# Stacking the last attention's first queries with selection products instead of a trip through memory

## The edit

The stack of half 12 no longer goes through memory; that of half 13 does, as before. A table of ones and zeros, sel_rows, is loaded into a part of phi that is free by then. For each of the eight pairs of heads, TensorE multiplies it with the three parts of the queries: part 0 goes to rows 0 to 63, part 1 to rows 64 to 111, and part 2 is added on rows 0 to 63, where its block of 16 (the fourth) has zeros so far. For this PARTS is reordered, in the stacks of all halves, keys and queries. Two pairs of heads fill one of the two PSUM slots (four banks); ScalarE copies slots 0 and 2, VectorE slots 1 and 3, as bf16 into the stack. The first score product waits for all four copies. The copies take rows 0 to 111 and leave the row of ones.

```diff
-PARTS = [(0, 0), (0, 1), (1, 0), (1, 1), (0, 2), (2, 0), (1, 2)]
+PARTS = [(0, 0), (0, 1), (0, 2), (2, 0), (1, 0), (1, 1), (1, 2)]
...
         if q == 12:
+            keys += [("qs", i) for i in range(4)]
...
+        sel_rows = phi_flat[:, 768:768 + 448].bitcast(BF16).rearrange("p (a c) -> p a c", a=8)
...
-        STACKS = {("k", 1): 0, ("k", 3): 1, 4: 2, 5: 3, 12: 4, 13: 5}
-        Q_STACK = {4: 0, 5: 1, 12: 2, 13: 3}
-        LAST_STACK = {("k", 3): ("k", 1), 4: ("k", 3), 5: 4, 12: 5, 13: 12}
+        STACKS = {("k", 1): 0, ("k", 3): 1, 4: 2, 5: 3, 13: 4}
+        Q_STACK = {4: 0, 5: 1, 13: 2}
+        LAST_STACK = {("k", 3): ("k", 1), 4: ("k", 3), 5: 4, 13: 5}
...
             sp.wait_ge(am_ready, 2)
+            load("sel_rows", sel_rows.bitcast(U16), t["sel_rows"])
             load("pair_sel", pair_sel.bitcast(U16), t["pair_sel"])
-            stack_queries(12)
             stack_queries(13)
...
+            def spread_queries():
+                pe.wait_ge(loaded["sel_rows"], 16)
+                for i in range(4):
+                    wait_s_free(pe, "qs", i)
+                    for part, rows, blocks in ((0, slice(0, 64), slice(48, 112)), (1, slice(64, 112), slice(48, 96)),
+                                               (2, slice(0, 64), slice(0, 64))):
+                        pe.wait_ge(split12, part + 1)
+                        for c in range(2):
+                            a = 2 * i + c
+                            last = mm(slot("qs", i)[rows, 2 * c:2 * c + 2, :].rearrange("p g c -> p (g c)"),
+                                      sel_rows[:, a, blocks], parts[:, part, :],
+                                      start=part < 2, stop=part > 0, skip_group_check=True)
+                    last.then_inc(s_full[S_USE["qs", i][0]], 1)
...
                 if n == 0:
-                    wait_stacked(pe, q)
+                    if q == 12:
+                        spread_queries()
+                        for i in range(4):
+                            wait_s_read(pe, "qs", i)
+                    else:
+                        wait_stacked(pe, q)
...
             def maxima3(q, n):
                 tt, u = n // 4, n % 4
+                if q == 12 and n == 0:
+                    for i in (1, 3):
+                        wait_s_full(dve, "qs", i)
+                        copy(qs[0][0:112, 2 * i:2 * i + 2, :].rearrange("p a c -> p (a c)"),
+                             slot("qs", i)[0:112, :, :].rearrange("p g c -> p (g c)")).then_inc(
+                            s_free[S_USE["qs", i][0]], 1)
...
+                        if q == 13:
+                            wait_s_full(dve, "qs", 3)
...
             def run_attn3(events):
                 for what, q, n in events:
+                    if what == "score_max" and (q, n) == (12, 0):
+                        for i in (0, 2):
+                            wait_s_full(act, "qs", i)
+                            copy(qs[0][0:112, 2 * i:2 * i + 2, :].rearrange("p a c -> p (a c)"),
+                                 slot("qs", i)[0:112, :, :].rearrange("p g c -> p (g c)")).then_inc(
+                                s_free[S_USE["qs", i][0]], 1)
...
+    sel_rows = (np.eye(128).reshape(128, 8, 1, 16) * np.array([0, 0, 0, 1, 1, 1, 0])[:, None] * 0x3F80).astype(
+        np.uint16).reshape(128, 8, 112)
```

More of the change, by code:

```diff
@@ L495, in build @@
         LOADS = ["const", "ctxT", "x", "wk0_0", "wq0_0", "wk0_4", "wq0_4", "wv0T", "wo0", "cols", "wide", "rows", "routerT", "w_exp0",
-                 "masks1", "masks3", "sel0", "sq", "phi", "u1", "v1", "u2", "v2b", "pair_sel", "gate3T", "w1T", "w3T",
+                 "masks1", "masks3", "sel0", "sel_rows", "sq", "phi", "u1", "v1", "u2", "v2b", "pair_sel", "gate3T", "w1T", "w3T",
                  "w2T", "b2_exp"]
@@ L535, in build @@
         quad_done = sem("quad_done")
+        split12 = sem("split12")
         nm_ready = sem("nm_ready")
@@ L1590, in project @@
                     free_t(v.tensor_scalar(qT[:, :], t_bank(key)[:, :], bias, dim ** -0.5, ALU.add, ALU.mult), key)
-                    if q in STACKS:
+                    if q == 12 or q in STACKS:
+                        done = split12 if q == 12 else split
+                        first = 0 if q == 12 else 3 * STACKS[q]
                         wait_t_read(dve, key)
                         for saved in parts_saved:
-                            dve.wait_ge(saved, 16 * STACKS[q])
-                        v.tensor_copy(parts[:, 0, :], qT[:, :]).then_inc(split, 1)
-                        dve.wait_ge(split, 3 * STACKS[q] + 1)
+                            dve.wait_ge(saved, 16 * STACKS[13 if q == 12 else q])
+                        if q == 13:
+                            wait_s_full(dve, "qs", 3)
+                        v.tensor_copy(parts[:, 0, :], qT[:, :]).then_inc(done, 1)
+                        dve.wait_ge(done, first + 1)
                         link(v.tensor_tensor(left[:, :], qT[:, :], parts[:, 0, :], ALU.subtract))
[L1599 to L1602, removed]
+                        v.tensor_copy(parts[:, 1, :], left[:, :]).then_inc(done, 1)
+                        dve.wait_ge(done, first + 2)
+                        v.tensor_tensor(parts[:, 2, :], left[:, :], parts[:, 1, :], ALU.subtract).then_inc(done, 1)
                 elif k in ("moe0", "moe3"):
@@ L2140 @@
         np.arange(KP) < SK, B)[None, None, :] * 0x3F80).astype(np.uint16).reshape(6, 16 * B * KP)
+    sel_rows = (np.eye(128).reshape(128, 8, 1, 16) * np.array([0, 0, 0, 1, 1, 1, 0])[:, None] * 0x3F80).astype(
+        np.uint16).reshape(128, 8, 112)
     arrays = {
-        "const": const, "head_rows": head_rows, "sel0": sel0, "pair_sel": pair_sel, "ctxT": ctx_pad,
+        "const": const, "sel_rows": sel_rows, "head_rows": head_rows, "sel0": sel0, "pair_sel": pair_sel, "ctxT": ctx_pad,
         "x": i["x"].reshape(B * S, D),
```

## What the kernel has to compute

```python
q = _split_heads(hidden_states @ q_w.T + q_b)
k = _split_heads(context @ k_w.T + k_b)
v = _split_heads(context @ v_w.T + v_b)
scores = jnp.einsum('bhqd,bhkd->bhqk', q, k) / jnp.sqrt(jnp.float32(HD))
scores = jnp.where(mask, -jnp.inf, scores)
probs = jax.nn.softmax(scores, axis=-1)
ctx = jnp.einsum('bhqk,bhkd->bhqd', probs, v)
```

## Where the time went without the edit

| | us |
|---|---|
| median of 3 runs | 585.85 |
| lowest and highest | 580.42, 587.21 |
| the profiled execution's own time | 584.34 |
| its span | 582.4 |
| TensorE busy | 423.6 (73%) |
| VectorE busy | 277.8 (48%) |
| ScalarE busy | 202.5 (35%) |
| chain: stores of the parts to the scratch | 3% |
| chain: loads of the query stacks from it | 2% |

### Its profile

One profiled execution on the slowest core, in us unless ns is written; L12 is line 12 of the kernel. 1 busy time (PEld: TensorE's weight loads), 2 busy tenths in 40 slices (PEclk: granted clock), 3 DMA queues, 4 the chain that ended last, 5 costly groups with the idle time before them and its releaser, 6 DMA issues.

```text
span 582.4 us, 5449 instructions
## 1 busy us (share of the span) xinstructions
PE 423.6 (73%) x1740; PEld 222.5 (38%) x1740; DVE 277.8 (48%) x674; ACT 202.5 (35%) x644; POOL 55.3 (10%) x52
## 2 busy tenths in 40 slices
PE   3968876998996556775789948512549878586796
PEld 3668864554442234443443325311111122232332
DVE  2453437337656467565422244364665334345243
ACT  1547634241000288784743321000003454131211
POOL 4034471110000000000000010010000000000000
PEclk9989989999998785866685775555555989597889
DMA  8940000220004358330000000004040000000000
GB/s 285 344 117 1 0 2 0 56 62 0 1 0 90 122 159 194 88 87 1 1 1 1 0 0 1 0 7 83 7 92 3 2 4 1 0 0 0 19 1 18
DMA packets 31942, 26.91 MB, mean 46 GB/s; under 512 B 2434, under 2 KB 30291, under 8 KB 31780
## 3 DMA queue, kind: packets, MB, share of 16 engines
q1 hardware_dynamic: 30296, 25.75, 16.6%
q10 hardware_dynamic: 1618, 0.82, 0.5%
HBM read 23.86 MB, written 2.58 MB: 45 GB/s over the span
## 4 chain that ended last, share of the span: by engine, by line
PE 54%; DVE 17%; ACT 11%; issue 8%; DMA 6%; POOL 2%; SPq 1%; POOLq 0%; DVEq 0%; ACTq 0%
PE psO L1055 9%; ACT probs L1851 6%; PE psS L1080 5%; PE psO L1097 3%; DMA parts_scratch<-parts 3%; PE psT L846 3%; PE psS L1043 2%; PE psO L863 2%; PE psS L823 2%; DVE xn L1364 2%; POOL rstd L2078 2%; PE psT L1183 2%; ACT pT L1738 2%; DMA early<-parts_scratch 2%; PE psS L940 2%
## 5 line engine op out<-in xcount | busy, mean ns | idle before, releaser
L1851 ACT ACTIVATE probs<-scores_sb,negmax 128x154 f32<-128x154 f32 x136 | 61.3, 559 | 59.3 <-DVE negmax L1394 50.6
L1055 PE MATMUL psO<-pT,experts 128*128 128x512 f32 x128 | 63.2, 623 | 0.0
L1549 DVE TENSOR_TENSOR pT<-psS,xnT 128x1024 f32<-128x1024 f32 x32 | 38.6, 1223 | 31.6 <-PE psS L1043 28.6
L2078 POOL TENSOR_TENSOR rstd<-vareps,expo 128x4 f32<-128x4 f32 x16 | 16.1, 1008 | 370.3 <-DVE vareps L1359 370.3
L846 PE MATMUL psT<-const,probs 128*128 128x128 f32 x192 | 39.2, 339 | 4.6 <-ACT pT L1738 4.3
L1080 PE MATMUL psS<-xnT,experts 128*128 128x512 f32 x72 | 37.4, 650 | 0.0
L940 PE MATMUL psS<-keyed,early 113*128 113x308 bf16 x64 | 19.6, 424 | 23.8 <-DMA early<-parts_scratch 14.9
L1435 DVE TENSOR_REDUCE negmax<-psS 128x4 f32<-128x616 f32 x32 | 24.2, 795 | 25.8 <-PE psS L940 25.2
L1738 ACT ACTIVATE xnT<-psT 128x512 f32<-128x512 f32 x16 | 9.6, 600 | 77.3 <-PE psT L1157 77.3
L846 PEld LDWEIGHTS psT<-const,probs 128*128 128x128 f32 x192 | 31.9, 214 | 8.3 <-ACT pT L1738 7.7
L1055 PEld LDWEIGHTS psO<-pT,experts 128*128 128x128 f32 x128 | 24.6, 198 | 22.5 <-issue 19.4
(11 more groups left out here) (256 smaller groups left out, 722.7 us busy)
## 6 DMA issues: line engine op xcount, KB each, us to landing
bias<-in_fside SPq DMA_DIRECT2D x8, 1232.0 KB, 7.5
early<-parts_scratch SPq DMA_DIRECT2D x28, 128.0 KB, 4.0
experts<-in_w_exp SPq DMA_DIRECT2D x1, 2048.0 KB, 11.3
parts_scratch<-parts SPq DMA_DIRECT2D x12, 128.0 KB, 2.3
sq<-in_sq SPq DMA_DIRECT2D x1, 704.0 KB, 12.6
phi<-in_phi SPq DMA_DIRECT2D x1, 616.0 KB, 11.6
experts<-in_w1T SPq DMA_DIRECT2D x1, 576.0 KB, 4.1
experts<-in_w3T SPq DMA_DIRECT2D x1, 576.0 KB, 5.1
```

Of the source, the lines that this page charges most:

```text
L1055: last = mm(psO[:, :], w_exp0[:, e, :], weighed[n % 4][:, i, :], start=e == 0, stop=e == E0 - 1)
L1549: v.tensor_tensor(weighed[n % 4], src, xnT[q % 2][:, :].unsqueeze(1).broadcast_to([128, 2, HT]), ALU.mult).then_inc(s_free[S_USE[q, n][0]], 1)
L1851: last = a(probs[:, ring, :, g], src[:, g, 0:SK], ACT.Exp, bias=negmax[:, ring, g:g + 1], accum_out=totals[:, g:g + 1])
L2078: g.tensor_tensor(rstd[:, :], vareps[:, :], expo[:, :], ALU.pow).then_inc(rstd_ready, 1)
```

## Measured

Change in run time: -0.6%.

| | before | after |
|---|---|---|
| median, us | 585.41 (20 runs) | 581.02 (20 runs) |
| lowest and highest | 580.42, 588.39 | 578.53, 586.34 |
| ratio, 95% interval | | 0.994 (0.9917 to 0.9963) |
| span of the profiled execution | 582.4 | 577.6 |
| its mean granted clock | 0.794 | 0.814 |

The kernel is faster by 0.6%: 0.006 x 585.4 is 3.5 us, and the interval reaches from 2.2 to 4.9 us. It is far under 2%. The medians lie 4.4 us apart and the means 3.3 us (584.83 and 581.53); what follows goes by the ratio.

What follows compares the result with a forecast made beforehand. Transfers were taken to bound the kernel where the change acts. Serial products (1.7 us later), overlapping ones (1.1 us earlier) and a clock rise (1 to 3 us off) averaged about 0.5 us less: 585.3 us, range 581.0 to 588.5.

Steps and rivals of the forecast that it cites:

- No change within 2%: Whole kernel: 585.3 us, chance 0.96 for within 2%, 0.02 each for faster or slower by over 2%.
- What bounds this stage is the round trip: First half's queries to first score product: one store and one load end the chain at 410.1 us, every compute engine waiting.
- Strictly serial products: First half's selection products one behind the other, 2.8 us a slot: last copy ends at 411.8 us, 1.7 us later than before.
- The overlapping case: Selection products writing different column groups overlap, four products' time instead of six: last copy ends at 409.0 us, 1.1 us earlier.
- the three slots behind the first: Selection products of the last three of four slots: 1.9 us each if overlapping, 2.8 us each if serial.
- the price of one product: One full-width selection product of 512 bf16 columns at clock 0.50: 1.86 / 4 = 0.465 us.
- VectorE's last copy at 1.25 us: End of the first half's new path: copy of 1024 columns, 1.25 us, estimated from a 616-column reduction of 0.77 us.
- A rise of the clock: TensorE dense for ten microseconds in the selection products: a rise here would take 1 to 3 us off the products behind.
- Everything later shifts as a block: All work behind the first half's first score product moves by whatever the path gains or loses.

Runs made afterwards that it cites:

- one product in six: The change with only the last of each slot's six products, all copies and waits kept, scores not the reference's: 580.52 us, ratio 0.9937.

## Review

### Why the prediction was right, and which of its terms were too small

The main cause of the outcome is the shorter way to the first half's score products. With the selection products and PSUM copies they start 8.95 us after the queries are cast to bf16, in two profiles of two. With the trip through memory they started 11.25 us after it in the kernel before, and 11.21 and 10.64 us in two kernels with the same trip, so the gain of path is 2.3 us, or some tenths less where the trip is quick. All that follows shifts by it. Two runs show it from both sides. The change with two idle copies more on VectorE, which put the start back to 11.48 us and left all products and every other edit in place, took 585.86 us, against 584.95 for the kernel before on the same chip (ratio 1.0012, interval 0.9984 to 1.0039); the change itself, when it was run again, came to a ratio of 0.9937 (0.991 to 0.9964). The gain was gone; 0.4 us of it went with the clock, which had fallen back by the time the delayed score products began. The kernel before with the same 24 products added beside the kept trip, whose start stayed at 11.21 us, took 585.13 us (ratio 1.0007, 0.9975 to 1.0039): no gain either. And with the stack left out entirely, the start at 2.40 us, the kernel took 575.79 us (ratio 0.9878, 0.9838 to 0.9919).

- **No change within 2%, the time between 581.0 and 588.5 us: right, but the size was missed.** The time was 581.02 us, ratio 0.994 (0.9917 to 0.9963). The forecast was 0.5 us of gain and the measured gain is 3.5 us (2.2 to 4.9). That the median fell 0.02 us inside the lower edge is luck: the change run again had a median of 580.63 us, below it.
- **What bounds this stage is the round trip, 11.2 us from cast to score, and TensorE waits at a clock of 0.50: right.** VectorE, which was said to wait too, had 1.8 us of work in the ten from 400 to 410 us.
- **Strictly serial products would make it 1.7 us slower: this case didn't occur, and giving it weight pulled the mean up.** The products for rows 0 to 63 (64 columns) and those for rows 64 to 111 (48 columns) overlapped. The last slot, all at the higher clock, shows it: each of its products is 0.38 us long, and those on the same columns start 0.22 us apart. Six in line would take 5 x 0.22 + 0.38 = 1.5 us and four 3 x 0.22 + 0.38 = 1.0 us; the six took 1.05 us. The Trainium skill's page "TensorEngine Tiling (Array Packing)", section "Key Properties", says that different tiles can run loads and matmuls in parallel; the trace agrees, for blocks of 64 and 48 columns side by side.
- **The overlapping case, 1.1 us earlier than before: too small; 2.3 us were measured.** The term that was mis-sized is the three slots behind the first, said to take 1.9 us each, 5.6 us in all. They took 3.86 us, from the start of ScalarE's first copy at 403.24 to that of VectorE's last at 407.10 us. Part of it is the price of one product: 0.465 us was a run of four divided by four, with the last one's end in it, while such products start 0.43 us apart. The larger part, about 1.8 us, is the clock, which the term took as 0.50 for all four slots: twelve products in fours at 0.43 us would have been 5.1 us, and they took 3.86 - 0.52 = 3.34 us without the wait told next. TensorE was busy from 400.3 us on, with short gaps, its clock rose from 0.50 to 1.00 (1.2 to 2.4 GHz) at about 404.2 us, inside the products, and the last slot took 1.05 us. The Trainium skill's page "TensorE: Matmul & The Clock Gate", section "What's actually happening", has the throttled clock as the default and activity as what releases it; the trace agrees, as the rise came behind 3.9 us of nearly unbroken products, where before, with TensorE idle, there was none.
- **The wait for a PSUM slot: put at nothing, and it cost 0.52 us.** Two slots serve four fillings, so the last one's products waited for VectorE's copy of the second, from 405.49 to 406.01 us. At 1.9 us a slot the copy of 1.2 us would have been done in time; once products are quicker than copies, the copies set the pace. With one product in six, products and copies took turns, and the path was 7.17 us long, only 1.8 us shorter than with all of them.
- **VectorE's last copy at 1.25 us, estimated from a reduction of 616 columns: right.** It took 1.23 us. The estimate left out the hand-over of 0.36 us from the copy's end to the first score product. In sum: the first slot was filled 3.50 us after the cast (3.25 forecast), three slots took 3.86 (5.6), the copy 1.23 (1.25) and the hand-over 0.36 (0), which is 8.95 us (10.1).
- **A rise of the clock takes 1 to 3 us off the products behind: too large for what the change surely does.** In both profiles of the change the stretch from the first half's first score product to the second half's cast took 15.36 us instead of 15.89, which is 0.5 us. In the dense stretch of the second half, from its first score product to the next layer norm, the first profile of the change took 31.7 us and the second 33.5, and before it was 33.4: that gain belongs to one execution. A real one is to be had there: with 11 idle products in the waits right ahead of it, the kernel before took that stretch in 30.6 us and 582.28 us in all (ratio 0.9964, 0.9934 to 0.9995).
- **Everything later shifts as a block: right within the intervals.** With the stack left out, 8.85 us less of path gave 7.1 us (4.7 to 9.5).

The path and the score stretch together account for 2.3 + 0.5 = 2.8 us, inside the interval of 2.2 to 4.9. Whether the remaining 0.7 us to the estimate of 3.5 is more than its uncertainty stays open. So does whether the products raise the share of executions in which the clock rises early in the dense stretch. The mean granted clock over all executions gives no sign of it. It was 0.8026 with the change (32 executions) and 0.7961 before (35), a difference of 0.0065, and the 6.8 us at full clock from 404.2 us on are worth 3.4 / 580 = 0.006 of it. An early rise in the dense stretch, some 7 us more at full clock, would be worth as much again in each execution that has it; with an uncertainty of 0.001 for each mean, the runs can't exclude one in a quarter of them.

### What to carry to other kernels

Where every engine waits for a store to memory and the load behind it, a rearrangement of rows by selection products is priced against the wait from the last piece of data to the first consumer, here (counted from the first cast) 11.25 us against 8.95 us; count the copies out of PSUM and the turns of product and copy on two slots, not the products alone. Test such a gain by putting its time back with idle work, which leaves every other edit in place; look at what the added wait does to the clock, as it fell here before the work behind the wait began. And where TensorE waits idle just ahead of a dense stretch, filler products can be worth something of their own: here 2.1 us (0.3 to 3.9), against 3.5 us (2.2 to 4.9) for the change.

### What the runs showed of the hardware

The granted clock took only two levels in these stretches, 0.50 and 1.00, and it answered to products whose results nobody reads: with them beside the kept trip it averaged 0.84 over 400 to 410 us, where before it was 0.50. One kernel's executions spread over some 9 us (578.07 to 587.38 for the one with the products beside the trip), and the dense stretch alone took 31.7 or 33.5 us in two profiles of the same kernel, according to when the clock rose in it. The trip of the second half's stack through memory, the same instructions each time, took 10.0 to 11.6 us from cast to score over the eight profiles. Products on different columns of TensorE did not keep to the order of the program: by the start times, the second slot's 48-column products began at 402.25 us, ahead of its 64-column products of part 0 at 402.99 us, which the program issues first.
